# A fused FFN, linear attention, FFN kernel: norm work moved on GpSimd, the shared up product in another bank, attention rows in another order

## The chip, the core and the metric

The kernel runs on one core of a Trainium2 chip. The metric is the device time of one execution in microseconds (us). Engines are TensorE (PE, its weight loads PEld), VectorE (DVE), ScalarE (ACT), GpSimd (POOL) and SyncE (SP).

## What is computed

4096 tokens of 128 numbers go through three residual blocks, each on the layer-normed input:

```python
x = x + 0.5 * ffn(layernorm(x))      # 16 experts of width 64, top 4 of 2 groups, and a shared expert
x = x + attention(layernorm(x))      # 16 heads of 8, random features exp(proj - norm), 64 of them
x = x + 0.5 * ffn(layernorm(x))      # same weights as the first

# in the FFN, for a token
y = sum_e combine[e] * (silu(x @ w_gate[e]) * (x @ w_up[e])) @ w_down[e]
y = y + (silu(x @ sw_gate) * (x @ sw_up)) @ sw_down
# in attention, for a batch of 256 tokens and a head
out = q' (k'^T v) / (q' sum(k') + 1e-6);  then out @ w_out + b_out
```

## The kernel before

x stays in SBUF from the first load to the store. Each engine has its own hand-written program; they meet only at counting semaphores (a wait for n credits), so the order of the work is the order of the calls in each engine's program.

**FFN** (called twice, `f0` 0 and 8). Eight chunks of 512 tokens: chunk 0 written out, chunks 1 to 5 a hardware loop, 6 and 7 written out. A chunk has nine blocks j: 0 to 7 are pairs of experts, 8 is the shared expert (`BLOCKS` 9, `PAIRS` 8). For each block TensorE makes a gate product (into `pG[:, j % 2]`, for block 8 into T0), an up product (into `pU[:, j % 2]`, for block 8 into pC), for pairs a broadcast of the combine weights into pC (L1228), and a down product of the block three before into pY. The large products are three passes (hi x hi, hi x lo, lo x hi: L1131 to L1133). ScalarE does silu (L579, L582), VectorE `weighted = pC * silu` (L891) and `gated = up * weighted` (L903), ScalarE rounds it to `gated_hi`, GpSimd makes `gated_lo = gated - gated_hi` (`lo_part`, L426), which the down product needs. Blocks 6, 7 and 8 of a chunk have their down products in blocks 0, 1, 2 of the next.

Woven in is the work for chunks ahead. Statistics of x for a later chunk at block 8 on VectorE (L741, L746); then GpSimd makes rstd (a power, L378) and shift (L387) in block 0 of the next chunk, in chunk 0 in block 1, each time after `lo_part`; ScalarE makes xn from them at block 1 (`ln_apply`, L505), chunk 0 at block 2; TensorE transposes xn (L1139) at the end of block 2 (3 in chunk 0), and makes logits at block 5; ScalarE does their sigmoid at block 6 (a table load before it and one behind it, before silu 7); VectorE does the routing in small steps and ends with combine_s (L869) at block 7; TensorE transposes that (L1156) between gate and up product of block 0, and ScalarE copies it to combine_t. Chunks 6 and 7 have no xn, logits or sigmoid.

**Attention.** 16 rows a of 256 tokens; rows 0, 1 and 12 to 15 written out, 2 to 11 a loop. Row a works on three rows at once: k and q features of row a (k units and q units on TensorE into pG, L1327 and L1336; exponentials on ScalarE, L641 and L648), kv product, output and projection of row a - 1 (L1371, L1383, L1390, L1396), and for row a + 1 the qkv product made at the end of the row before (L1295), its hi and lo split and squares (`qk_hi`, `qk_lo`), norms (L626, L628, on VectorE L1012, L1014), and transposes of the k and q stacks (L1302) that `stack_copy` moves out of T0 (ScalarE) and T1 (VectorE). The next qkv product writes the same T0 and T1. Credits: a feature unit waits for the exponential of the unit two before.

The waits of the shared expert and of a chunk's first up product before the change:

```python
if j == PAIRS:
    pe.wait_ge(s_used, m0 + (j + S_CREDIT))                   # all eight weighted
elif prev or j >= 2:
    pe.wait_ge(gated_done, n0 + (before + 1 + Q_CREDIT))      # the bank's last reader
...
if prev:                                                      # ahead of pC, j == 0
    pe.wait_ge(gated_done, n0 + Q_CREDIT)                     # all nine of the chunk before
```

## Time and profile before

| what | us |
|---|---|
| median of 3 runs (626.87 to 627.18) | 627.1 |
| profiled execution | 623.51 |
| its span | 621.7 |
| PE busy | 529.8 (85%) |
| DVE busy | 406.9 (65%) |
| ACT busy | 405.1 (65%) |
| POOL busy | 253.9 (41%) |
| idle of PE ahead of the shared up product in pC, x10 (behind `weighted`) | 10.2 |
| idle of PE ahead of the transposes of xn into T, x52 (behind xn on ACT) | 13.3 |
| idle of PE ahead of the transposes of o, x64 (behind o_sb) | 13.6 |
| idle of PE ahead of the qkv products, x64 (behind x_t) | 7.1 |

All parts are of one profiled execution. Busy is the time in which an engine runs an instruction; matmuls overlap in the record, so a row's duration is longer than its step. An idle time in square brackets stands ahead of the instruction, with what ended it. The x counts are instructions, not waits.

### The profile page before, as it was taken

Reading aid. Unit: us, or ns where it says so; the run is one execution under the profiler, and the core shown is the slowest. Engines: PE = TensorE matmul, PEld = TensorE weight load, DVE = VectorE, ACT = ScalarE, POOL = GpSimd, SP = SyncE. Lnnn points to the kernel's source line nnn. Section 1 sums busy time; section 2 is a strip of 40 time slices with the busy share of each in tenths; the row PEclk is TensorE's granted clock in tenths of the full one; section 3 lists DMA queues with packets and bytes.
Section 4 is the critical chain, followed back from the end, with each engine's and each line's share of the span. In section 5 each row is a group of like instructions: output and inputs, shape, how many; then the busy total and the mean of one; then the engine's idle time right before and its main releaser. Section 6 shows DMA issues by size and latency. Waiting matters only on the chain.

```text
span 621.7 us, 11835 instructions
## 1 busy us (share of the span) xinstructions
PE 529.8 (85%) x3280; PEld 400.2 (64%) x3280; DVE 406.9 (65%) x1251; ACT 405.1 (65%) x820; POOL 253.9 (41%) x287
## 2 busy tenths in 40 slices
PE   1498998899999787888988889958998999989996
PEld 0366776676778565666766667635676776767884
DVE  3786876777767645655565555557776877776853
ACT  3467666766665446777777777746667676776553
POOL 2356455464555431112122121213455555464554
PEclk9999999999999989999999999978999999999999
DMA  6300000000000000000000000000000000000000
GB/s 199 107 3 1 0 0 1 0 0 0 1 0 2 1 0 1 2 3 0 0 0 0 0 0 2 1 2 2 1 2 17 17 0 17 17 0 17 18 0 34
DMA packets 5934, 7.22 MB, mean 12 GB/s; under 512 B 904, under 2 KB 5392, under 8 KB 5904
## 3 DMA queue, kind: packets, MB, share of 16 engines
q1 hardware_dynamic: 5472, 5.10, 2.7%
q10 hardware_dynamic: 432, 1.77, 0.8%
q8 instruction: 13, 0.21, 0.1%
q14 instruction: 17, 0.14, 0.1%
HBM read 4.77 MB, written 2.10 MB: 11 GB/s over the span
## 4 chain that ended last, share of the span: by engine, by line
PE 38%; ACT 11%; issue 7%; DVE 6%; POOL 1%; ACTq 1%; POOLq 0%; DVEq 0%
PE pU L1350 3%; PE T L1302 3%; PE T L1295 2%; PE pG L1131 2%; PE pG L1133 2%; PE pG L1132 2%; PE pC L1228 2%; PE pG L1336 2%; PE pY L1131 2%; PE pY L1133 2%; PE pY L1132 2%; PE pU L1131 2%; PE pU L1132 2%; PE pU L1133 2%; PE pC L1383 2%
## 5 line engine op out<-in xcount | busy, mean ns | idle before, releaser
L426 POOL TENSOR_TENSOR gated_lo<-gated,gated_hi 128x512 fp32r<-128x512 f32 x144 | 185.9, 1291 | 192.6 <-ACT gated_hi L498 192.6
L891 DVE TENSOR_TENSOR weighted<-pC,silu_g 128x512 f32<-128x512 f32 x128 | 88.1, 688 | 91.6 <-ACT silu_g L579 61.9
L579 ACT ACTIVATE silu_g<-pG 128x512 f32<-128x512 f32 x128 | 76.3, 596 | 73.9 <-PE pG L1133 70.1
L498 ACT ACTIVATE gated_hi<-gated 128x512 fp32r<-128x512 f32 x144 | 90.2, 626 | 14.3 <-DVE gated L903 13.6
L903 DVE TENSOR_TENSOR gated<-pU,weighted 128x512 f32<-128x512 f32 x128 | 88.5, 691 | 6.8 <-DVE weighted L891 3.1
L1131 PE MATMUL pY<-gated_hi,w_hi 128*128 128x512 f32 x144 | 56.6, 393 | 2.0 <-POOL gated_lo L426 2.0
L1133 PE MATMUL pY<-gated_hi,w_lo 128*128 128x512 f32 x144 | 56.4, 392 | 0.0
L1131 PE MATMUL pG<-x_hi,w_hi 128*128 (+1 forms) x128 | 56.3, 440 | 0.0
L1132 PE MATMUL pY<-gated_lo,w_hi 128*128 128x512 f32 x144 | 56.3, 391 | 0.0
L1228 PE MATMUL pC<-combine_t,sel_r 128*128 128x512 f32 x128 | 52.2, 408 | 3.2 <-ACT combine_t L498 2.4
L465 POOL TENSOR_TENSOR X<-X,bout_rows 128x256 f32 (+1 forms) x16 | 11.6, 726 | 101.8 <-DVE X L1041 101.8
L648 ACT ACTIVATE silu_g<-pG 128x512 f32<-128x512 f32 x64 | 38.5, 602 | 21.4 <-PE pG L1336 21.4
L1131 PE MATMUL pU<-x_hi,w_hi 128*128 (+1 forms) x128 | 52.1, 407 | 0.0
L1133 PE MATMUL pG<-x_hi,w_lo 128*128 (+1 forms) x128 | 51.0, 398 | 0.0
L1132 PE MATMUL pG<-x_lo,w_hi 128*128 (+1 forms) x128 | 50.9, 398 | 0.0
L1133 PE MATMUL pU<-x_hi,w_lo 128*128 (+1 forms) x128 | 50.8, 397 | 0.0
L1132 PE MATMUL pU<-x_lo,w_hi 128*128 (+1 forms) x128 | 50.7, 396 | 0.0
L1302 PE MATMUL T<-ident,stack 128*104 128x128 f32 x256 | 33.4, 273 | 2.2 <-DVE stack L1014 1.2
L641 ACT ACTIVATE exp_k<-pG 128x512 f32<-128x512 f32 x64 | 34.7, 602 | 0.2 <-PE pG L1327 0.2
L1228 PEld LDWEIGHTS pC<-combine_t,sel_r 128*128 128x128 f32 x128 | 24.1, 189 | 15.1 <-ACT combine_t L498 4.1
L1131 PEld LDWEIGHTS pY<-gated_hi,w_hi 128*128 128x128 f32 x144 | 27.2, 189 | 9.5 <-POOL gated_lo L426 3.7
L505 ACT ACTIVATE xn<-X,shift,rstd 128x128 f32 (+1 forms) x48 | 19.8, 482 | 18.4 <-POOL shift L387 18.4
(157 smaller groups left out, 1109.4 us busy)
## 6 DMA issues: line engine op xcount, KB each, us to landing
X<-x_dram SPq DMA_DIRECT2D x8, 256.0 KB, 2.7
out_dram<-X SPq DMA_DIRECT2D x8, 256.0 KB, 2.1
exp_k<-wall_dram ACTq DMA_DIRECT2D x1, 576.0 KB, 4.9
silu_g<-wall_dram ACTq DMA_DIRECT2D x1, 576.0 KB, 6.2
gated<-wall_dram ACTq DMA_DIRECT2D x1, 576.0 KB, 10.3
sel_raw<-pair_sel_dram SPq DMA_DIRECT2D x4, 128.0 KB, 8.3
wqkv_sb<-wqkv_dram SPq DMA_DIRECT2D x1, 192.0 KB, 2.9
rf_raw<-rft_dram SPq DMA_DIRECT2D x12, 2.0 KB
```

Of the source, the lines that this page charges most:

```text
L426: nc.gpsimd.tensor_tensor(gated_lo[:, j % 3], gated[:, j % 3], gated_hi[:, j % 3].bitcast(F32), ALU.subtract).then_inc(gated_lo_done, 1)
L498: return nc.scalar.activation(o, i, ACT.Copy)
L579: nc.scalar.activation(silu_g[:, j % 4], pG[:, j % 2], ACT.Silu).then_inc(silu_done, 1)
L641: nc.scalar.activation(exp_k[:, cols], pG[:, u % 2], ACT.Exp, scale=NF ** -0.5).then_inc(exp_done, 1)
L648: nc.scalar.activation(exp_q[:, u * CT:(u + 1) * CT], pG[:, u % 2], ACT.Exp, scale=NF ** -0.5).then_inc(exp_done, 1)
L891: tt(weighted[:, j % 2], pC[:], silu_g[:, j % 4], ALU.mult).then_inc(s_used, 1)
L903: tt(gated[:, j % 3], up, factor, ALU.mult).then_inc(gated_done, 1)
L1131: nc.tensor.matmul(o, w_h, x_h, start=start, stop=False)
L1132: nc.tensor.matmul(o, w_h, x_l, start=False, stop=False)
L1133: return nc.tensor.matmul(o, w_l, x_h, start=False, stop=stop)
L1228: nc.tensor.matmul(pC[:], sel_r[:, j * P:(j + 1) * P], combine_t[:], start=True, stop=True).then_inc(c_ready, 1)
L1302: last = nc.tensor.transpose(bank[0:STACK, i * BT + t * P:i * BT + (t + 1) * P], stack[:, 2 * QG * t + 2 * s + i, :].bitcast(F32), ident[:])
```

## The change

On GpSimd, rstd and shift come ahead of `lo_part` in their block. On TensorE and VectorE the shared up product uses `pU[:, 0]`; the waits for the bank are by its last readers: block j for `gated` j - 2, block 0 for all nine `gated` of the chunk before, block 1 for eight. The wait ahead of pC goes. In attention, TensorE makes the first two k units of row a + 1 at the end of row a, ahead of the qkv product of row a + 2, and q unit 0 ahead of the k-stack transposes; ScalarE does the exponentials of k units 0 and 1 ahead of `qk_hi`, o_sb ahead of k unit 2's exponential and the norms behind it, and the copy of x_t ahead of q unit 3's exponential. VectorE's order of attention is as before.

```diff
 # GpSimd, ffn
                     for j in range(BLOCKS):
+                        if j == (0 if prev else 1) and nxt2:
+                            rstd_of(c + (2 + ln0), TILES)
+                            shift_of(c + (2 + ln0), TILES, c + shift0(f0))
                         if j >= 1:
                             lo_part(n0 + (j - 1), j - 1)
                         elif prev:
                             lo_part(n0 - 1, BLOCKS - 1)
-                        if j == (0 if prev else 1) and nxt2:
-                            rstd_of(c + (2 + ln0), TILES)
-                            shift_of(c + (2 + ln0), TILES, c + shift0(f0))
...
 # ScalarE, attention
             def row(a, p):
-                if has(a, 1):
-                    qk_hi(a + 1, 0)
-                    qk_hi(a + 1, 1)
                 if has(a, 0):
                     k_features(a, 0)
                     k_features(a, 1)
                 if has(a, 1):
-                    norms(a + 1)
+                    qk_hi(a + 1, 0)
+                    qk_hi(a + 1, 1)
                 if has(a, -1):
                     o_copy(a - 1)
                 if has(a, 0):
                     k_features(a, 2)
+                if has(a, 1):
+                    norms(a + 1)
+                if has(a, 0):
                     k_features(a, 3)
                     q_features(a, 0)
...
                     kv_copy(a)
+                if has(a, 2):
+                    x_t_copy(a + 2)
+                if has(a, 0):
                     q_features(a, 3)
                 if has(a, 1):
                     stack_copy(a + 1, 0)
-                if has(a, 2):
-                    x_t_copy(a + 2)
...
 # VectorE, ffn
+                        up = pU[:, j % 2]
                         if j < PAIRS:
                             dve.wait_ge(s_used, m0 + (j + 1 + S_CREDIT))
-                            up, factor = pU[:, j % 2], weighted[:, j % 2]
+                            factor = weighted[:, j % 2]
                         else:
                             dve.wait_ge(silu_done, n0 + (j + 1 + SILU_CREDIT))
-                            up, factor = pC[:], silu_s[:]
+                            factor = silu_s[:]
...
 # TensorE, ffn
-                        if j == PAIRS:
-
-                            pe.wait_ge(s_used, m0 + (j + S_CREDIT))
-                        elif prev or j >= 2:
-                            pe.wait_ge(gated_done, n0 + (before + 1 + Q_CREDIT))
+                        if j >= 2:
+                            pe.wait_ge(gated_done, n0 + (j - 2 + 1 + Q_CREDIT))
+                        elif prev:
+
+                            pe.wait_ge(gated_done, n0 + ((0 if j == 0 else -1) + Q_CREDIT))
...
-                                if prev:
-
-                                    pe.wait_ge(gated_done, n0 + Q_CREDIT)
...
 # TensorE, attention
+            def first_k_units(a):
+                pe.wait_ge(qk_even_ready, 2 * a + 1)
+                k_unit(a, 0)
+                k_unit(a, 1)
+
             def row(a, p):
-                if has(a, 0):
-
-                    pe.wait_ge(qk_even_ready, 2 * a + 1)
-                    k_unit(a, 0)
-                    k_unit(a, 1)
...
                 if has(a, -1):
                     transpose_o(a - 1)
+                if has(a, 0):
+
+                    pe.wait_ge(qk_even_ready, 2 * a + 2)
+                    q_unit(a, 0)
                 if has(a, 1):
                     transpose_k_stack(a + 1)
                 if has(a, 0):
-
-                    pe.wait_ge(qk_even_ready, 2 * a + 2)
-                    q_unit(a, 0)
                     kv_product(a, 0, p)
...
                     transpose_kv(a)
+                if has(a, 1):
+                    first_k_units(a + 1)
                 if has(a, 2):
                     qkv_product(a + 2)
...
             pe.wait_ge(rf_ready, 2)
+            first_k_units(0)
             attention(pe, row)
```

## Rows read from the trace of the kernel before

**Rows 1.** busy time by stage: stretch, length, busy us (instructions), clock, DMA share, GB/s

```profile
492.43:517.43 25.00, 22.82 (x109) 17.46 (x108) 18.28 (x56) 17.25 (x33) 13.26 (x13) 1.00 0.03 10
572.70:593.50 20.80, 20.80 (x95) 17.04 (x94) 16.20 (x46) 11.79 (x23) 11.32 (x10) 1.00 0.04 14
306.64:317.75 11.11, 9.68 (x101) 7.26 (x99) 6.43 (x21) 8.23 (x21) 2.27 (x4) 1.00 0.00 0
```

**Rows 2.** timeline of a loop chunk of FFN 2, TensorE: start, us, instruction [idle before]

```profile
495.19 0.50 PE L1131 MATMUL pC<-x_hi,w_hi 128*128 x1 [1.03 <-DVE weighted L891]
...
497.53 0.48 PE L1131 MATMUL pU<-x_hi,w_hi 128*128 x1
...
499.14 0.50 PE L1228 MATMUL pC<-combine_t,sel_r 128*128 128x512 f32 x1
...
505.34 0.66 PE L1139 MATMUL T<-ident,xn 128*128 128x128 f32 x4 [1.15 <-ACT xn L505]
```

**Rows 3.** timeline of the same stretch, VectorE, ScalarE and GpSimd

```profile
494.44 0.69 DVE L891 TENSOR_TENSOR weighted<-pC,silu_g 128x512 f32<-128x512 f32 x1 [1.77 <-ACT silu_g L579]
...
496.28 0.23 DVE L869 TENSOR_TENSOR combine_s<-combine,combine_s 128x64 fp32r<-128x64 f32 x1
496.43 0.68 DVE L903 TENSOR_TENSOR gated<-pC,silu_s 128x512 f32<-128x512 f32 x1
...
497.81 1.11 ACT L498 ACTIVATE combine_t<-T 32x128 fp32r<-32x128 f32 x4 [1.28 <-PE T L1156]
...
498.28 0.38 DVE L746 BATCH_NORM_AGGREGATE meanvar<-stats 128x2 f32<-128x6 f32 x4 [0.16 <-DVE stats L741]
...
501.38 0.63 ACT L498 ACTIVATE gated_hi<-gated 128x512 fp32r<-128x512 f32 x1 [0.33 <-DVE gated L903]
...
501.84 1.03 POOL L378 TENSOR_TENSOR rstd<-vareps,minus_half 128x4 f32<-128x4 f32 x1
...
503.64 1.65 ACT L505 ACTIVATE xn<-X,shift,rstd 128x128 f32 x4 [1.62 <-POOL shift L387]
```

**Rows 4.** timeline of FFN 2 at the start of chunk 7

```profile
592.13 0.69 DVE L903 TENSOR_TENSOR gated<-pC,silu_s 128x512 f32<-128x512 f32 x1 [0.21 <-PE pC L1133]
...
593.26 0.48 PE L1131 MATMUL pU<-x_hi,w_hi 128*128 128x512 f32 x1
```

**Rows 5.** timeline of FFN 2 in chunk 6, and the line view of L785

```profile
576.57 1.29 POOL L426 TENSOR_TENSOR gated_lo<-gated,gated_hi 128x512 fp32r<-128x512 f32 x1 [0.30 <-ACT gated_hi L498]
...
577.35 0.58 DVE L785 TENSOR_TENSOR pair_sums<-sfc 128x48 f32<-128x48 f32 x1
...
L785 DVE TENSOR_TENSOR pair_sums<-sfc x16: 198/200/584, 21.1 to 577.3; 128x48 f32<-128x48 f32 x16
```

**Rows 6.** timeline of FFN 2 in chunk 0, TensorE

```profile
432.90 0.63 PE L1139 MATMUL T<-ident,xn 128*128 128x128 f32 x4 [0.73 <-ACT xn L505]
```

**Rows 7.** timeline of one attention row

```profile
309.62 0.48 PE L1336 MATMUL pG<-qk_r,rf_r 104*128 104x256 f32 x2
...
310.14 0.60 ACT L648 ACTIVATE silu_g<-pG 128x512 f32<-128x512 f32 x1 [0.51 <-PE pG L1336]
...
312.39 1.55 PE L1295 MATMUL T<-wqkv_sb,x_t 128*128 128x384 f32 x4 [0.51 <-ACT x_t L498]
...
313.41 0.38 ACT L498 ACTIVATE stack<-T 128x256 fp32r<-128x256 f32 x1 [1.16 <-PE T L1295]
...
316.30 0.26 ACT L628 ACTIVATE norm<-ln_n 128x64 f32<-128x64 f32 x1
...
317.09 0.66 PE L1383 MATMUL pC<-ident,o_sb 128*128 128x128 f32 x4 [0.92 <-ACT o_sb L498]
...
317.58 1.04 PE L1302 MATMUL T<-ident,stack 128*104 128x128 f32 x8
```

**Rows 8.** timeline of the first attention row

```profile
236.31 0.93 PE L1327 MATMUL pG<-rf_r,qk_r 104*128 104x256 f32 x4
...
237.08 0.38 ACT L621 ACTIVATE squares<-T 128x256 f32<-128x256 f32 x1
```

More of the change, by code:

```diff
@@ L1188, in chunk @@
                             pe.wait_ge(scores_ready, f + 2)
+                        up = pU[:, j % 2]
                         if j < PAIRS:
-                            gate, up = pG[:, j % 2], pU[:, j % 2]
+                            gate = pG[:, j % 2]
                             if prev or j >= 2:
@@ L1196, in chunk @@
                         else:
-                            gate, up = T0[:], pC[:]
+                            gate = T0[:]
                             if prev:
```

## The prediction

> **What bounds the kernel now.** I read the table of busy time by stage first [rows 1], then the timeline of a loop chunk of the second FFN engine by engine, then one attention row in the same way. They give three things. A chunk of the FFN loop lasts 25.00 us. A chunk near the end, with the same 89 matmuls of 512 columns but no norm and no gating scores for a chunk two ahead, lasts 20.80 us and TensorE is busy all of it at a granted clock of 1.00; one such matmul therefore moves TensorE on by about 0.23 us. An attention row lasts 11.11 us with no engine full. So TensorE is the bound in the FFN where nothing is waited for, and the loop chunk is 4 us longer because of short extra products and two stalls. In the timeline of TensorE [rows 2] the stalls are: 1.03 us ahead of the shared up product (pC, 495.19), and 1.15 us ahead of the transposes of xn (505.34). Both idle times are counted from the modelled end of the matmul before, which is 0.16 us later than its slot, so the delays are 1.19 and 1.31 us.
>
> **Why these stalls are there.** The shared up product lies in pC, and pC is free only when VectorE has read it for `weighted` 7, at 494.44; that instruction waited 1.77 us for silu 7, which stands behind a table load on ScalarE [rows 3]. The xn transposes wait for ScalarE's xn (503.64 to 505.29), which waited 1.62 us for GpSimd's shift; GpSimd began the power for rstd at 501.84, though the last statistics were there at 498.66 [rows 3]. It stood behind the `gated_lo` split of the last block of the chunk before.
>
> **Shared up product in pU.** It now waits for `gated` 6, which is ahead of `weighted` 7 on VectorE, so it starts 1.19 us earlier, at 494.00. Not all of that is kept. The next chunk's first up product uses the same bank, and now waits for all nine `gated` of the old chunk: the ninth ends at 497.11 [rows 3]. TensorE gets there like this: six matmuls and a short transpose bring it to the next gate at 495.5, three more to 496.2; the combine transpose must wait for combine_s, ready at 496.51; the up product then starts at 497.2 instead of 497.53. Of the 1.19 us only 0.33 are left: VectorE's chain silu 7, weighted 7, gated 7, combine_s, gated 8 is late next. But six matmuls later comes the first broadcast product (pC, 499.14 now). It also waited for combine_t, copied by ScalarE from 497.81 to 498.92; with the combine transpose 0.9 us earlier that is ready at 498.0, and pC starts at 498.57. **Gain 0.57 us.** Where no table load lies at the end of a chunk the new wait costs nothing: gated 8 ended at 592.82 and the up product came at 593.26 [rows 4], cover 0.44 us; if that cover were gone it would cost what it overran, twice in each FFN at most.
>
> **Norm scale and shift first on GpSimd.** Four instructions change places with a split, nothing is added. The statistics end at 498.66 as before, because they hang on gated 8. From the start of the power to the start of xn is 1.80 us (501.84 to 503.64), and the small addition ahead of it is 0.32, so shift allows xn from about 500.85. ScalarE has xn behind gated_hi 0 (501.38 now, 0.57 earlier after the change), done at 501.4. So xn runs 501.4 to 503.1, and TensorE, without a stall, gets to the transposes at 503.4 instead of 505.34: 503.4 is pC at 498.57 and 21 matmuls. The wait is gone, with 0.3 us in hand. What is put behind on GpSimd is the split of block 8: it starts when shift is done, about 500.65, and takes 1.30 (the length in [rows 5]), to 501.95; its down product comes at 502.7 (three matmuls ahead of the xn transposes), cover 0.7 us. The split of block 0 follows at once to 503.25; its down product is a block later. Sum of both edits in one loop chunk: 505.34 minus 503.4, **1.94 us**.
>
> One thing takes back a little. In [rows 5] VectorE's addition of two SBUF operands (pair_sums) began at 577.35 and lasted 0.58 us; it ended at 577.93, 0.07 us after GpSimd's split ended at 577.86, where the other 15 of its kind have a median of 0.20. After the change the split of block 0 runs at 501.95 to 503.25, just where the pair_sums of a loop chunk want to start (502.1). I let them wait until 503.3, which starts VectorE's unbroken stretch of blocks 2 to 5 about 0.3 us late; the x_lo at the stretch's end is wanted by the logits about when it is done, and has moved 0.2 us further forward than TensorE has, so I let 0.1 us of the 0.3 reach TensorE. I take 1.85 us a loop chunk. The Trainium skill, in "SBUF — State Buffer", section "SBUF: two separate sides", says that VectorE and GpSimd share a port pair as an exclusive lock, held for a whole instruction, also where VectorE reads two SBUF inputs against a GpSimd operation that reads SBUF. By that rule the wait is certain wherever the two meet, and the chunk's gain would be 1.85; without it 1.94. The trace agrees [rows 5].
>
> FFN sum: five loop chunks of 1.85 = 9.25. Chunk 0 of each FFN has 0.73 us of the xn wait [rows 6], a delay of 0.89; there the split of block 0 is put behind the norm work and holds the first down product by 0.4, so 0.5. The start of chunk 6, where pC had no slack of its own, gives 0.35. That is 10.1 for one FFN, **20.2 us** for two.
>
> **Attention.** In [rows 7] the k-stack transpose of a row starts at 317.58; the one before it lies 11.10 us earlier, at 306.48. The cycle: TensorE works to the end of the row, waits 0.51 us for the x_t copy, starts the qkv product at 312.39; 3.91 us later ScalarE does the norms' second step (316.30), after the splits, squares and their sum; 0.89 us after that the k-stack transpose could start (317.19), but the transpose of o stands in front of it, having waited 0.92 us for o_sb, which ScalarE copies behind the norms. After the change: q unit 0 leaves the stretch behind the k-stack transpose (0.41 less), the two k units join it ahead of qkv (0.76 more). The old stretch from the transpose to qkv is 5.91 us, and 5.27 without its wait (0.51, and 0.13 of modelled end); with 0.41 taken out and 0.76 put in qkv starts 5.62 us after the transpose, at 312.10 instead of 312.39. (A unit's length is that of the pairs in [rows 7, 8] without the pipeline's tail.) ScalarE must have freed the bank by then: q unit 2's exponential starts 0.52 us after its matmul [rows 7], so at 309.7 with q unit 2 0.41 earlier, and frees ScalarE at 310.2; then come kv_t, x_t, the fourth exponential and the stack copy, about 1.65 us together: 311.9, just in time. The k exponentials fill ScalarE's 1.16 us idle ahead of `stack` (313.41 now), to 312.9, before the product is there at 313.12. So the norms come 0.29 earlier, and o_sb, copied before them, no longer holds the transpose of o: another 0.39. Next transpose at 316.01 + 0.89 = 316.90, period 10.42, **0.68 less**; I take 0.65. Bounds: at the low end 0.2 (only the q unit leaves and something takes the rest), at the high end 1.1 (TensorE and ScalarE then have hardly a gap). There are 14 such periods: 9.1 us.
>
> The first row loses. There the k units come behind qkv as before (236.31, [rows 8]), and ScalarE now takes their exponentials first: 236.83 to 237.8, then four steps of 0.28, so that the last squares start at 238.68 instead of 237.08: 1.6 us once. The last two rows have no qkv product and win the q unit's place, about 0.5. Sum: 9.1 - 1.6 + 0.5 = **8.0 us**.
>
> **Total.** 20.2 + 8.0 = 28.2 us. The profiled execution took 623.5 us (span 621.7), so 595.3; the median of the runs is 3.6 us above the profiled one, and so is my forecast: 627.1 - 28.2 = **598.9 us**.
>
> **Rivals.**
> 1. *Attention keeps its period.* The k exponentials or the norms behind k unit 2 slip by what is won (the stack copy has only some 0.2 us in hand). For: three waits of TensorE come within 0.3 us of each other. Then 9.1 is lost: 608.
> 2. *The FFN keeps half.* VectorE's stretch of blocks 2 to 5 or the locked additions become the limit, and a loop chunk wins 1.0. For: VectorE has hardly a break in blocks 2 to 5. Against: that stretch starts with silu 2, which moves with xn. Ten times 0.85 less gain: 607.
> 3. *More in attention*, 1.0 a row: 594.
> 4. *Slower.* The 1.6 us loss of the first row happens in every row, because the k units, which wait for the fourth q exponential, come late and ScalarE, which takes instructions in order, holds the qk splits behind them. 15 rows x 1.6 = 24 us against 20.2 from the FFN and 0.5: 630. It decides from 1.4 us a row on. Against: the fourth exponential ends at 311.4, and k unit 1 is wanted at 311.72.
> 5. *A stall remains instead*: the new wait on `gated` 8 is met late because VectorE is held by the port, and the xn gain alone stays; about 605.
>
> That TensorE, fuller now, would be throttled is spoken against by 20.80 us of full load at clock 1.00.
>
> **Chances.** Forecast 0.56; rival 1 0.14; rival 2 0.10; rival 3 0.08; rival 4 0.06 (a third of it with a cost near 1.4 us a row, so no change); rival 5 0.06. Range 593 to 610: it takes in rivals 1, 2, 3 and 5. Within 0.2% (1.3 us, about what a measurement of this kernel can tell from no change) 0.02; slower 0.04; faster 0.94.
>
> **What would show it.** Right: no idle ahead of the shared up product; the up product of a loop chunk's start waiting for `gated`, about 1 us; no idle ahead of the xn transposes; loop chunks of 23.15 us; attention rows of 10.4 to 10.5; TensorE waiting for norm_split ahead of the k-stack transpose, and not for o_sb. Wrong: loop chunks above 24, rows above 10.9, or ScalarE idle ahead of the k exponentials in the steady rows.

## The result, and the profile after

The changed kernel takes 599.46 us (median of 4 runs, 599.05 to 600.8) where the kernel before, run beside it, takes 626.99 us (626.24 to 627.18). The ratio is 0.9576, 95% interval 0.9541 to 0.961: 27.5 us less. The forecast was 598.9 us, in a range of 593 to 610.

| | before | after |
|---|---|---|
| profiled execution, us | 623.5 | 599.05 |
| its span, us | 621.7 | 597.2 |
| mean granted TensorE clock in it | 0.989 | 0.98 |
| FFN 1, first combine transpose to first k-stack transpose | 204.02 | 192.96 |
| attention, from there to the first combine transpose of FFN 2 | 191.97 | 188.05 |
| FFN 2, from there to the end | 198.18 | 188.56 |
| FFN loop chunk, combine transpose to combine transpose | 25.0 | 23.04 |
| steady attention row, mean of 13 | 11.13 | 10.59 |

The two profiled executions differ by 24.5 us and the medians by 27.5. The other runs of the kernel before that stand beside the experiments have a mean clock of 0.979 in 16 of 18 and take 625.2 to 627.7 us; the one other that has 0.989 takes 623.9, and the one that has 0.986 takes 626.6. So the profiled execution of before was one with less time at the lower clock, and a comparison with it takes some 3 us from the change. That the clock makes all of the 3 us isn't shown.

First the busy time by stage: a loop chunk, chunk 6 and an attention row of the kernel after, with the columns of [rows 1].

```profile
478.23:501.27 23.04, 22.52 (x107) 17.70 (x107) 18.96 (x57) 16.97 (x32) 13.21 (x13) 1.00 0.03 11
547.44:568.77 21.33, 21.12 (x94) 17.27 (x95) 16.78 (x48) 11.84 (x23) 12.10 (x10) 1.00 0.04 14
296.44:306.96 10.52, 9.87 (x99) 7.04 (x99) 6.46 (x22) 8.39 (x21) 2.28 (x4) 1.00 0.00 0
```

A loop chunk now holds 22.5 us of TensorE work in 23.04 us. A row holds 9.87 in 10.52. Chunk 6, counted like this, took 20.9 us before and takes 0.4 us more now; the part on the prediction comes back to it.

The timeline of a loop chunk of FFN 2 after, TensorE (start, us, instruction, idle before it). It answers to [rows 2].

```profile
478.23 0.33 PE L1159 MATMUL T<-ident,combine_s 128*128 128x128 f32 x1 [0.25 <-DVE combine_s L871]
...
478.83 0.50 PE L1134 MATMUL pU<-x_hi,w_hi 128*128 x1 [0.27 <-DVE gated L906]
...
480.33 0.39 PE L1229 MATMUL pC<-combine_t,sel_r 128*128 128x512 f32 x1
...
485.09 0.60 PE L1142 MATMUL T<-ident,xn 128*128 128x128 f32 x4
```

The same stretch after, VectorE, ScalarE and GpSimd. It answers to [rows 3].

```profile
476.10 0.69 DVE L893 TENSOR_TENSOR weighted<-pC,silu_g 128x512 f32<-128x512 f32 x1 [1.77 <-ACT silu_g L579]
...
477.43 0.48 DVE L869 CAST combine_s<-combine 128x64 fp32r<-128x64 f32 x1
...
478.09 0.68 DVE L906 TENSOR_TENSOR gated<-pU,silu_s 128x512 f32<-128x512 f32 x1
...
483.92 0.98 DVE L787 TENSOR_TENSOR pair_sums<-sfc 128x48 f32<-128x48 f32 x1
...
482.45 0.63 ACT L498 ACTIVATE gated_hi<-gated 128x512 fp32r<-128x512 f32 x1 [0.34 <-DVE gated L906]
482.99 1.64 ACT L505 ACTIVATE xn<-X,shift,rstd 128x128 f32 x4
...
476.57 1.29 POOL L426 TENSOR_TENSOR gated_lo<-gated,gated_hi 128x512 fp32r<-128x512 f32 x1 [1.10 <-ACT gated_hi L498]
...
480.42 0.24 POOL L375 TENSOR_SCALAR vareps<-meanvar 128x4 f32<-128x4 f32 x1 [0.89 <-DVE meanvar L748]
480.74 1.03 POOL L378 TENSOR_TENSOR rstd<-vareps,minus_half 128x4 f32<-128x4 f32 x1
...
482.13 0.20 POOL L387 TENSOR_TENSOR shift<-neg_mean,rstd 128x4 f32<-128x4 f32 x1
482.28 2.55 POOL L426 TENSOR_TENSOR gated_lo<-gated,gated_hi 128x512 fp32r<-128x512 f32 x2
```

Both stalls of [rows 2] are gone. The shared up product has no idle ahead of it, though `weighted` 7 still waits 1.77 us for silu 7. In its place stand two short waits, 0.25 us ahead of the combine transpose and 0.27 us ahead of the up product of the next chunk, and the second names `gated`, here `gated` 8. GpSimd begins with the norm as soon as the statistics are there: it now idles 0.89 us for them, where before it came late from a split. ScalarE's xn no longer waits for shift, and ends at 484.63, 0.46 us ahead of its transposes. The shift's old place is taken by two splits in one piece (2.55 us), and `pair_sums` beside them takes 0.98 us.

The attention row after, TensorE, then ScalarE and VectorE around the norms. It answers to [rows 7].

```profile
296.44 1.05 PE L1303 MATMUL T<-ident,stack 128*104 128x128 f32 x8 [0.60 <-DVE stack L1017]
...
301.38 0.72 PE L1328 MATMUL pG<-rf_r,qk_r 104*128 104x256 f32 x4
302.05 1.60 PE L1296 MATMUL T<-wqkv_sb,x_t 128*128 128x384 f32 x4
...
305.37 0.66 PE L1384 MATMUL pC<-ident,o_sb 128*128 128x128 f32 x4
...
306.96 0.84 PE L1303 MATMUL T<-ident,stack 128*104 128x128 f32 x6 [0.60 <-DVE stack L1017]
...
303.08 0.38 ACT L498 ACTIVATE stack<-T 128x256 fp32r<-128x256 f32 x1
...
304.72 0.60 ACT L498 ACTIVATE o_sb<-pU 128x512 f32<-128x512 f32 x1 [0.37 <-PE pU L1372]
305.21 0.59 ACT L641 ACTIVATE exp_k<-pG 128x512 f32<-128x512 f32 x1
305.69 0.35 ACT L626 ACTIVATE ln_n<-n,norm_least 128x64 f32<-128x64 f32 x1
306.07 0.26 ACT L628 ACTIVATE norm<-ln_n 128x64 f32<-128x64 f32 x1
...
304.92 0.67 DVE L1008 TENSOR_REDUCE n<-squares 128x64 f32<-128x512 f32 x1
```

The two k units run right ahead of the qkv product, and neither x_t nor o_sb holds TensorE any more. One wait is left, 0.60 us for the scaled stack: the row is now bound by the chain qkv, stack, squares, n, ln, norm, stack.

### The profile page after: what moved, and what is told of

It is laid out like the page before. It is cut to its first block, busy times and chain, and to the rows that moved or that the text cites. A ratio compares the mean times of both kernels' runs of the same rounds, so it can differ in the third digit from the quotient of the medians.

```text
span 597.2 us, 11839 instructions
## 1 busy us (share of the span) xinstructions
PE 533.4 (89%) x3280; PEld 402.6 (67%) x3280; DVE 415.0 (69%) x1251; ACT 405.3 (68%) x820; POOL 253.4 (42%) x287
## 3 DMA queue, kind: packets, MB, share of 16 engines
q10 hardware_dynamic: 432, 1.77, 0.8%
## 4 chain that ended last, share of the span: by engine, by line
PE 46%; ACT 8%; DVE 6%; issue 4%; POOL 1%; ACTq 0%; POOLq 0%; DVEq 0%
PE T L1303 5%; PE T L1296 4%; PE pU L1351 3%; PE pU L1372 3%; PE pU L1134 2%; PE pG L1134 2%; PE pU L1135 2%; PE pC L1229 2%; PE pU L1136 2%; PE pG L1136 2%; PE pG L1135 2%; PE pY L1134 2%; PE pG L1337 2%; PE pY L1136 2%; PE pY L1135 2%
## 5 line engine op out<-in xcount | busy, mean ns | idle before, releaser
L893 DVE TENSOR_TENSOR weighted<-pC,silu_g 128x512 f32<-128x512 f32 x128 | 88.2, 689 | 63.3 <-ACT silu_g L579 35.8
L498 ACT ACTIVATE gated_hi<-gated 128x512 fp32r<-128x512 f32 x144 | 90.0, 625 | 13.5 <-DVE gated L906 12.8
L1134 PE MATMUL pU<-x_hi,w_hi 128*128 (+1 forms) x144 | 58.7, 408 | 3.1 <-DVE gated L906 3.1
L1135 PE MATMUL pU<-x_lo,w_hi 128*128 (+1 forms) x144 | 57.1, 397 | 0.0
L1136 PE MATMUL pU<-x_hi,w_lo 128*128 (+1 forms) x144 | 56.9, 395 | 0.0
L648 ACT ACTIVATE silu_g<-pG 128x512 f32<-128x512 f32 x64 | 38.3, 599 | 11.1 <-PE pG L1337 11.1
L1303 PE MATMUL T<-ident,stack 128*104 128x128 f32 x256 | 34.6, 278 | 10.5 <-DVE stack L1017 9.6
L641 ACT ACTIVATE exp_k<-pG 128x512 f32<-128x512 f32 x64 | 36.1, 593 | 3.1 <-PE pG L1328 3.1
L1303 PEld LDWEIGHTS T<-ident,stack 128*104 128x104 f32 x256 | 28.2, 132 | 13.9 <-issue 12.7
L1134 PEld LDWEIGHTS pU<-x_hi,w_hi 128*128 128x128 f32 x144 | 27.4, 190 | 11.1 <-DVE gated L906 5.4
```

The lines of the kernel that those rows point to most:

```text
L498: return nc.scalar.activation(o, i, ACT.Copy)
L641: nc.scalar.activation(exp_k[:, cols], pG[:, u % 2], ACT.Exp, scale=NF ** -0.5).then_inc(exp_done, 1)
L648: nc.scalar.activation(exp_q[:, u * CT:(u + 1) * CT], pG[:, u % 2], ACT.Exp, scale=NF ** -0.5).then_inc(exp_done, 1)
L893: tt(weighted[:, j % 2], pC[:], silu_g[:, j % 4], ALU.mult).then_inc(s_used, 1)
L1134: nc.tensor.matmul(o, w_h, x_h, start=start, stop=False)
L1135: nc.tensor.matmul(o, w_h, x_l, start=False, stop=False)
```

## The experiments

Each kernel is the changed one with one thing altered. The medians of the kernel before beside them were 627.07 us (first four kernels) and 626.55 us (last four), 9 runs each. Chunk lengths are counted from combine transpose to combine transpose, row lengths from k-stack transpose to k-stack transpose.

### The norm behind the split again

```diff
                     for j in range(BLOCKS):
-                        if j == (0 if prev else 1) and nxt2:
-                            rstd_of(c + (2 + ln0), TILES)
-                            shift_of(c + (2 + ln0), TILES, c + shift0(f0))
                         if j >= 1:
                             lo_part(n0 + (j - 1), j - 1)
                         elif prev:
                             lo_part(n0 - 1, BLOCKS - 1)
+                        if j == (0 if prev else 1) and nxt2:
+                            rstd_of(c + (2 + ln0), TILES)
+                            shift_of(c + (2 + ln0), TILES, c + shift0(f0))
```

> The changed kernel with GpSimd's order of before (split first, then rstd and shift), the other two parts kept. Theory: xn is late again on TensorE by about 1.35 us in each of ten loop chunks and 0.5 in each chunk 0, so loop chunks of about 24.4 us (23.04 in the changed kernel), the idle time ahead of the xn transposes back, total 599.5 + 14.5 = 614. Rival: the earlier start of the chunk had already moved the split of block 8 and with it the norm work, so the order is worth nothing: 600. The port: pair_sums, which took 0.98 us where it met a split, should be back near 0.20.

Measured 612.24 us (611.62 to 613.62), ratio to the kernel before 0.9762 (0.9747 to 0.9777): 12.8 us more than with the change whole. Loop chunks take 24.1 to 24.3 us, 1.1 to 1.2 more where 1.35 had been expected. The two profiled executions are 14.5 us apart: 12.3 of it lie in the chunks, and 2.4 behind the last combine transpose of FFN 1, where the clock is at half twice, from 202.8 and from 216.4, and once in the changed kernel. The line view, the xn transposes and `pair_sums` (with the number of instructions, busy us, mean ns, idle before and its releasers):

```profile
L1142 PE MATMUL T<-ident,xn 128*128 128x128 f32 x52 | 8.7, 287 | 14.0 <-ACT xn L505 10.2 <-DVE v_ones L999 2.0 <-DVE xn L756 1.9
...
L787 DVE TENSOR_TENSOR pair_sums<-sfc 128x48 f32<-128x48 f32 x16 | 4.0, 251 | 0.0
```

The same two lines of the changed kernel:

```profile
L1142 PE MATMUL T<-ident,xn 128*128 128x128 f32 x52 | 8.0, 274 | 3.3 <-DVE xn L756 1.8 <-DVE v_ones L999 1.4
...
L787 DVE TENSOR_TENSOR pair_sums<-sfc 128x48 f32<-128x48 f32 x16 | 12.1, 757 | 0.0
```

The 10.2 us of waiting for ScalarE's xn come and go with the place of four small GpSimd instructions. `pair_sums` is three times as long with the change, 8.1 us over 16 instructions, and back to its 0.25 us without it. In the changed kernel it takes 0.93 to 1.17 us in each of the ten loop chunks.

### The shared up product in pC again

```diff
-                        up = pU[:, j % 2]
+                        up = pU[:, j % 2] if j < PAIRS else pC[:]
...
-                        if j >= 2:
-                            pe.wait_ge(gated_done, n0 + (j - 2 + 1 + Q_CREDIT))
-                        elif prev:
-
-                            pe.wait_ge(gated_done, n0 + ((0 if j == 0 else -1) + Q_CREDIT))
+                        if j == PAIRS:
+                            pe.wait_ge(s_used, m0 + (j + S_CREDIT))
+                        elif prev or j >= 2:
+                            pe.wait_ge(gated_done, n0 + (before + 1 + Q_CREDIT))
```

> The changed kernel with the shared up product back in pC and the waits of before. Theory: most of the 1.19 us that the bank frees is eaten by the wait for gated 8 and combine_s, so undoing it costs only 0.57 a table-load boundary: 10 x 0.57 + 0.7 = 6.4 us, 606. Rival: the whole 1.19 us is kept, at twelve boundaries: 14 us, 613.5. Idle ahead of the shared up product is back at about 1.03 us ten times, the wait of the next chunk's up product gone.

Measured 608.41 us (605.63 to 608.68), ratio 0.9692 (0.9669 to 0.9714): 9.0 us more. Loop chunks take 23.61 to 23.65 us, 0.58 more than 23.04, and the last of each loop 23.5. The line view has the wait of before again:

```profile
L1134 PE MATMUL pC<-x_hi,w_hi 128*128 x10 | 5.0, 498 | 10.1 <-DVE weighted L893 10.1
```

A wait of 1.0 us at each of ten boundaries was worth 0.58 us, not 1.0: the rest is taken by the next waits in the row, as the prediction's 0.57 had it. That isn't yet the 9.0 us, where 6.4 had been expected. In the profiled executions, 9.2 us apart, the ten loop chunks lose 5.4 us and the two chunks 0 lose 2.2, while the two chunks 6 win 0.8, so 6.8 lie in the chunks. The other 2.4 lie behind the last combine transpose of FFN 1 (35.82 us for 33.39), with the clock at half twice, from 207.6 and from 214.4. That they belong to the edit isn't shown.

This kernel is also the norm edit alone in the FFN, and the one above the bank alone. From 25.0 us a chunk they win 1.4 and 0.8; together 1.96, so 0.2 us is counted twice.

### Attention rows in the order of before

The functions `row` of ScalarE and TensorE are those of before; the FFN keeps the change. TensorE's part, cut:

```diff
             def row(a, p):
+                if has(a, 0):
+                    pe.wait_ge(qk_even_ready, 2 * a + 1)
+                    k_unit(a, 0)
+                    k_unit(a, 1)
...
+                if has(a, 1):
+                    transpose_k_stack(a + 1)
                 if has(a, 0):
                     pe.wait_ge(qk_even_ready, 2 * a + 2)
                     q_unit(a, 0)
-                if has(a, 1):
-                    transpose_k_stack(a + 1)
...
-                if has(a, 1):
-                    first_k_units(a + 1)
                 if has(a, 2):
                     qkv_product(a + 2)
```

> The changed kernel with TensorE's and ScalarE's attention order of before. Theory from the two traces: 0.54 us a row kept over 13 rows, 0.35 at the end, 3.5 lost in the first row (1.8 by ScalarE's order, 1.65 by a lower granted clock), so attention as a whole gives 3.9 us and this kernel takes 603.4. Rival: the first row's loss is chance, attention gives the 8.0 us of the forecast: 607.5. Rows of 11.1 us, first row 8.5.

Measured 604.95 us (602.86 to 606.3), ratio 0.9645 (0.9622 to 0.9667). Rows take 11.1 us. So the new order is worth 5.5 us by medians, and the FFN edits the other 22.1. In the profiles of this kernel and the changed one the attention stage takes 193.9 and 188.05 us, 5.8 apart. Both have a stretch at half clock in the first rows, 3.4 us here and 6.8 in the changed kernel.

### ScalarE's old order in row 0 alone

```diff
             def row(a, p):
+                first_row = isinstance(a, int) and a == 0
+                if first_row:
+                    qk_hi(a + 1, 0)
+                    qk_hi(a + 1, 1)
                 if has(a, 0):
                     k_features(a, 0)
                     k_features(a, 1)
-                if has(a, 1):
+                if has(a, 1) and not first_row:
```

> The changed kernel, but in attention's row 0 alone ScalarE does the splits and squares (qk_hi) ahead of the first two k exponentials, as before the change. Theory: these exponentials waited 2.90 us for the k units and held the splits; with them goes 1.8 us, and since TensorE then has no long idle time its granted clock doesn't fall to 0.50 in the first row, another 1.65: 599.5 - 3.4 = 596. Rival 1: the clock falls at that place whatever the order is, only 1.8 is won: 597.7. Rival 2: the delay comes from TensorE's order, nothing is won: 599.5.

Measured 596.56 us (596.08 to 597.58, 5 runs), ratio 0.9522 (0.9509 to 0.9535). The first row, ScalarE, in the changed kernel and then in this one:

```profile
226.13 1.08 ACT L641 ACTIVATE exp_k<-pG 128x512 f32<-128x512 f32 x2 [2.90 <-PE pG L1328]
227.10 0.39 ACT L498 ACTIVATE stack<-T 128x256 fp32r<-128x256 f32 x1
```

```profile
225.70 0.38 ACT L498 ACTIVATE stack<-T 128x256 fp32r<-128x256 f32 x1 [1.62 <-PE T L1300]
...
226.75 0.39 ACT L498 ACTIVATE stack<-T 128x256 fp32r<-128x256 f32 x1 [0.39 <-PE T L1300]
...
227.29 1.09 ACT L641 ACTIVATE exp_k<-pG 128x512 f32<-128x512 f32 x2
```

In the changed kernel ScalarE stands 2.90 us and waits for k products, though the qkv product, begun at 223.99, could be split from about 224.8 (an estimate: in the second kernel the first split starts 0.85 us behind the start of that product). The first row falls from 10.27 to 8.81 us (8.46 in before). And the row behind it falls from 12.53 to 10.38. The busy time by stage for rows 0 and 1, after and then this kernel (the third figure from the right is the granted clock):

```profile
220.64:230.91 10.27, 6.29 (x34) 4.35 (x35) 4.14 (x10) 5.52 (x14) 1.55 (x3) 0.91 0.01 2
230.91:243.44 12.53, 11.78 (x92) 7.98 (x93) 5.33 (x18) 8.14 (x20) 1.56 (x3) 0.80 0.00 0
```

```profile
221.50:230.31 8.81, 6.00 (x34) 4.17 (x35) 4.24 (x10) 5.63 (x14) 1.56 (x3) 1.00 0.00 0
230.31:240.69 10.38, 9.63 (x93) 6.53 (x93) 5.34 (x18) 8.14 (x20) 1.56 (x3) 1.00 0.01 2
```

The first row's loss of order is 1.5 us, and 2.1 more lie in row 1, where TensorE had the clock at half (1.2 GHz) from 229 to 236 in the changed kernel and at full here. That the two go together isn't shown, and two kernels speak against it: the one with the rows of before had its clock at half from 229.2 to 232.6, at the start of its row 1 (12.43 us, 10.88 before the change), and so did the last kernel below, though both have ScalarE's old order in row 0.

These 3.6 us are more than the 3.0 between the two profiled spans. Chunk 0 of FFN 2 gives 0.3 more, and 1.0 is lost ahead of attention (193.96 us for 192.96), in code that is the same in both: the clock is at half from 208.8 there instead of from 205.1.

### ScalarE's old order with TensorE's new one

```diff
             def row(a, p):
+                if has(a, 1):
+                    qk_hi(a + 1, 0)
+                    qk_hi(a + 1, 1)
                 if has(a, 0):
                     k_features(a, 0)
                     k_features(a, 1)
                 if has(a, 1):
-                    qk_hi(a + 1, 0)
-                    qk_hi(a + 1, 1)
+                    norms(a + 1)
                 if has(a, -1):
                     o_copy(a - 1)
...
                 if has(a, 1):
                     stack_copy(a + 1, 0)
+                if has(a, 2):
+                    x_t_copy(a + 2)
```

> The changed kernel with ScalarE's attention order of before and TensorE's new one. Theory: ScalarE's order carries the attention gain; with the norms back ahead of o_sb, q unit 0 now also stands behind the transpose of o, so the k-stack transpose comes 0.4 us later than before the change: rows of about 11.5 us instead of 10.58, 13 x 0.9 = 12 us lost, 1.8 won in the first row: 609.5. Rival: TensorE's order carries it, rows stay near 10.6 and the total near 598 to 600.

Measured 612.71 us (608.27 to 614.88), ratio 0.9763 (0.9721 to 0.9806), mean clock 0.967 to 0.983. Most rows take 11.2 to 11.35 us; three with a stretch at half clock take 12.7 to 12.9. TensorE's timeline has a wait of before again:

```profile
300.43 0.66 PE L1382 MATMUL pC<-ident,o_sb 128*128 128x128 f32 x4 [0.92 <-ACT o_sb L498]
```

TensorE's new order on its own wins nothing in a row, 0.1 to 0.2 us are lost; the gain needs ScalarE's new order. Which of its three moves gives it wasn't tried apart; the wait that is back is the one for o_sb, which ScalarE here copies behind the norms again.

### TensorE's old order with ScalarE's new one

```diff
             def row(a, p):
+                if has(a, 0):
+                    pe.wait_ge(qk_even_ready, 2 * a + 1)
+                    k_unit(a, 0)
+                    k_unit(a, 1)
...
-                if has(a, 1):
-                    first_k_units(a + 1)
                 if has(a, 2):
                     qkv_product(a + 2)
```

> The changed kernel with TensorE's attention order of before and ScalarE's new one: what the fourth rival of the prediction described, k units made behind the qkv product while ScalarE wants their exponentials ahead of the splits. Theory: the first row's 1.8 us loss then happens in every row, on top of the 11.1 us of before less what the earlier o_sb gives (0.4): rows of about 12.4 us, 599.5 + 14 x 1.8 = 625. Rival: the qkv product is started early enough by the earlier x_t copy to hide it, rows of 11.1: 607.

Measured 644.53 us (643.49 to 645.62), ratio 1.0291 (1.0268 to 1.0315): slower than the kernel before. Rows at full clock, then a stretch of 17 us with less (busy time by stage), and ScalarE in such a row (timeline):

```profile
303.80:316.43 12.63, 9.90 (x99) 7.05 (x99) 6.41 (x22) 8.23 (x20) 2.28 (x4) 1.00 0.01 1
316.43:328.89 12.46, 9.81 (x98) 7.13 (x99) 6.42 (x22) 8.23 (x20) 2.28 (x4) 1.00 0.00 0
333.00:350.00 17.00, 14.05 (x134) 10.72 (x126) 7.66 (x27) 10.87 (x27) 3.01 (x5) 0.90 0.00 0
```

```profile
311.69 1.08 ACT L641 ACTIVATE exp_k<-pG 128x512 f32<-128x512 f32 x2 [2.09 <-PE pG L1328]
312.66 0.39 ACT L498 ACTIVATE stack<-T 128x256 fp32r<-128x256 f32 x1
```

This is the prediction's fourth rival, made on purpose: k units that come behind the qkv product, and a ScalarE that takes their exponentials ahead of the splits. It costs 1.4 us a row against the kernel before at full clock (12.55 for 11.13; the rival's price was 1.6), and 2.0 against the change. 14 rows of 2.0 would be 28 of the 45 us. The rest goes with the clock, a mean of 0.88 from 220 to 455 us where the changed kernel has 0.96 in its attention: nine of the 13 steady rows hold a stretch at half clock and take 13.8 to 15.3 us, together 16 us more than nine rows of 12.5. The 625 us that had been expected left this out. So the two orders work only as a pair, and the change has both.

### The route split one block earlier

With both stalls gone, the first thing that holds TensorE at a boundary is combine_s (0.25 us, in the timeline after), and VectorE makes it between `gated` 7 and `gated` 8. Its inputs are there a block earlier.

```diff
                                 route_guard(f + 1, steps)
                                 route_inverse(f + 1, steps)
                                 route_weights(f + 1, steps)
-                            if j == 7:
                                 route_split(f + 1, steps)
```

> The changed kernel with VectorE's combine_s (two small instructions) moved from behind gated 7 to behind the routing weights at block 6, where VectorE waits 1.77 us for silu 7. Theory: VectorE's chain behind silu 7 is what is left of the boundary stall; it gets 0.65 us shorter, TensorE's waits for combine_s (0.25) and for gated 8 (0.27) go, and each of the twelve table-load boundaries wins 0.6: loop chunks of 22.45 us, total 599.5 - 7.2 = 592.3. Rival: the combine weights' copy to combine_t or the norm chain is late next, and less than 0.2 a boundary is won: 597 or more.

Measured 592.31 us (590.95 to 592.84, 5 runs), ratio 0.9449 (0.9431 to 0.9467). Loop chunks take 22.2 to 22.4 us. The timeline, TensorE, GpSimd and VectorE:

```profile
473.96 0.27 PE L1158 MATMUL T<-ident,combine_s 128*128 128x128 f32 x1
...
474.29 0.19 PEld L1133 LDWEIGHTS pU<-x_hi,w_hi 128*128 128x128 f32 x1 [0.43 <-DVE gated L906]
...
470.27 1.33 POOL L426 TENSOR_TENSOR gated_lo<-gated,gated_hi 128x512 fp32r<-128x512 f32 x1 [3.19 <-ACT gated_hi L498]
...
470.49 1.16 DVE L869 CAST combine_s<-combine 128x64 fp32r<-128x64 f32 x1
471.68 0.23 DVE L871 TENSOR_TENSOR combine_s<-combine,combine_s 128x64 fp32r<-128x64 f32 x1
...
473.56 0.68 DVE L906 TENSOR_TENSOR gated<-pU,silu_s 128x512 f32<-128x512 f32 x1
```

combine_s is ready 2 us ahead of its transpose and no wait is left there. `gated` 8 is still what comes last for the up product: it ends at 474.24, and the product starts at 474.29, 0.33 us behind the combine transpose (0.60 in the changed kernel, 0.02 in chunk 6 of the kernel before). So of the wait for `gated` 8 about half is left.

The conversion that begins combine_s (L869) takes 1.16 us here. It started 0.22 us behind a GpSimd split and ended 0.05 us after it, like `pair_sums` above, though it reads one SBUF tensor and not two. 12 of its 16 take 1.16 to 1.22 us, the other four, which meet no split, 0.20. Here that lies in the time in which VectorE waited 1.77 us for silu 7, of which 0.31 us are left. In the changed kernel the conversion meets a split as well: it starts at 477.43 and ends at 477.91, 0.05 us behind the split that began at 476.57, so it takes 0.48 us for 0.20, and so it did before the change. The difference of 0.28 us stands in the chain for which TensorE waits at the boundary. How much of the 7 us is due to it wasn't tried apart.

### Both improvements

The kernel of the section above with ScalarE's old order in row 0.

> x_split6 and x_row0 in one kernel. Theory: they lie in different stages, so the gains add: 7.2 + 2.9 us, 589.4. Rival: the lower granted clock comes back somewhere else as the stages shift in time, and 1.5 to 3.5 us of it are lost: 591 to 593.

Measured 589.27 us (588.81 to 590.23, 5 runs), ratio 0.9407 (0.939 to 0.9423). It is the fastest, 10.2 us below the changed kernel, and by the medians the two gains add (7.2 and 2.9). Stage by stage they don't quite. Row 0 takes 8.82 us, as it should, but row 1 takes 11.86 where the kernel with row 0 alone took 10.38, because the clock was at half from 226.2 to 229.6 (busy time by stage, row 1):

```profile
226.37:238.23 11.86, 11.12 (x93) 7.61 (x93) 5.33 (x18) 8.14 (x20) 1.57 (x3) 0.86 0.01 1
```

So the rival of the expectation came true in part. Against the kernel with the split alone 2.3 us are won in attention and 0.6 in chunk 0 of FFN 2 (22.63 for 23.26), which there began with 4.9 us at half clock and here with none. That the medians add to 0.1 us is partly luck.

## Why the prediction came out as it did

**The total.** Forecast 28.2 us of gain, measured 27.5, from 20.2 + 8.0 where the medians show 22.1 + 5.5. The profiled executions give 11.06 and 9.62 us for the two FFNs, 20.7, and 3.9 for attention; they differ in clock as well, so the two parts are known to some 1.5 us. The FFN gave more than forecast and attention less; the near hit of the total is partly these two against each other. It also rests on adding the 3.6 us between the median and the profiled execution: that went with the clock (0.989 for 0.979), and the changed kernel's profiled execution had the common clock of the others. Without it the forecast would have been 595.3.

**FFN, the shared up product.** In the loop chunks the steps came as put. The new wait on `gated` 8 is there (0.27 us), the combine transpose waits for combine_s (0.25 us), and with the transpose between them they are the wait of about 1 us that the prediction named as a sign. The bank's value is 0.58 us a chunk where 0.57 stood, when the norm work is already moved; alone it is 0.8. From the up product to pC the forecast had 1.37 us (1.50 measured), from there to the xn transposes 4.83 (4.76).

**FFN, the norm first.** The chain came as put: the wait for xn is gone at all loop chunks, with 0.46 us in hand (0.3 forecast). The split of block 8 held no down product in the loop. In chunk 0 the split of block 0 did, as put: the down product waits 0.49 us for `gated_lo` at 36.03 and 0.37 at 417.58, where 0.4 stood.

**The port.** `pair_sums` began at 483.92 and ended at 484.90, 0.07 us after the second split (482.28 plus 2.55), the same distance as in [rows 5]. The Trainium skill, in "SBUF — State Buffer", section "SBUF: two separate sides", has the pair of ports as an exclusive lock for a whole instruction, where VectorE has two SBUF inputs against a GpSimd operation that reads SBUF. By that rule the wait comes in every such chunk, and the trace agrees: a mean of 757 ns for 251, and 0.93 us or more in every loop chunk. What missed is what I let it cost. 0.1 us a chunk had been put on TensorE, and a loop chunk won 1.96 us where 1.85 was forecast and 1.94 without that toll. No wait of TensorE stands behind `pair_sums`: a loop chunk has only the two at its start, behind combine_s and `gated` 8, and VectorE waits 1.77 us for silu 7 ahead of both, which is room enough for 0.8 us; that this is where it goes isn't shown. What the forecast left out is another VectorE step that a split holds: the conversion to combine_s, by some 0.28 us in every loop chunk, before the change as after. It stands directly ahead of the combine transpose.

**Chunks 0 and 6.** From chunk 0's to chunk 7's combine transpose the FFNs won 10.3 and 9.6 us for a forecast of 10.1 each. The sum hides three terms that missed. The loop chunks gave 9.7 for 9.25. Chunk 0 gave 1.0 and 0.4 for 0.5: the second began with 4.6 us at half clock, where in the profile of before that had ended by 0.1 us into the chunk, and in the kernel with ScalarE's old order in row 0, which has 0.9 us of it, the chunk takes 23.14 us for 23.47. And chunk 6, from which 0.35 us of gain had been forecast, became longer by 0.40 and 0.44. Its start, before and then after:

```profile
572.35 0.27 PE L1156 MATMUL T<-ident,combine_s 128*128 128x128 f32 x1
572.37 0.48 PE L1131 MATMUL pU<-x_hi,w_hi 128*128 128x512 f32 x1
```

```profile
547.44 0.30 PE L1159 MATMUL T<-ident,combine_s 128*128 128x128 f32 x1 [0.35 <-DVE combine_s L871]
547.95 0.50 PE L1134 MATMUL pU<-x_hi,w_hi 128*128 128x512 f32 x1 [0.21 <-DVE gated L906]
```

The up product now starts 0.51 us behind the combine transpose and 0.02 before, and in this chunk no later step gives that back. With the shared up product in pC chunk 6 takes 20.91 us again, and chunks 5 and 6 together 44.44 us for 44.46: the bank wins nothing at this boundary.

The first FFN has 0.8 us more behind the combine transpose of chunk 7. That goes with the clock. Its stretch at half begins 17.8 us behind that transpose and 21.5 us in the profile of before, and the part took 33.4 and 34.2 us. Of four other kernels with the FFN code of the changed one, the one whose stretch begins 18 us behind takes 33.3 us, and the three where it begins 21.6 to 22.4 us behind take 34.3.

**Attention, the period.** This term was too large: 10.59 us a row for 10.42 to 10.45. The qkv product comes 5.61 us after the transpose (forecast 5.62), and the next transpose 0.89 after the norm, as put. The step that failed is the middle one. 3.91 us from qkv to norm was carried over from before and became 4.02. The third k exponential, which the new order puts ahead of the norms, runs at 305.21; n is ready at 305.59, and the norms' first step starts at 305.69. That makes the rows of 10.52. In the row before it, of 10.61 us, the same step is later still: n is ready at 295.00, the norms start at 295.17, behind the exponential of 294.69, and qkv to norm is 4.09. The rows lie between 10.52 and 10.64, but for the last of the 13 (10.81). No run has the third exponential behind the norms, so this rests on reading two rows. 14 rows at 0.54 us are 7.6 us, not 9.1.

**Attention, the ends.** The first row lost 1.81 us (1.6 forecast, by the mechanism that was put), the last two won 0.35 (0.5). So the sum by order is 7.6 - 1.8 + 0.35 = 6.1 us, near the 5.5 to 5.8 of the experiment. In the profiled executions only 3.9 are seen, because row 1 ran at half clock for its first part (12.53 us for 10.88); the forecast had nothing for that, and spoke of the clock under full load alone.

**The rivals.** Attention kept 5.5 of its 8.0 us by the medians, so rival 1 is out, and the FFN gave all of it, which puts out 2 and 5. Rival 4 is a true mechanism, but not of this change: it needs TensorE's old order. At the point that the prediction named for it TensorE has no wait: the k units run from 301.38, and the fourth exponential (L648) is at 300.90 to 301.52 on ScalarE.

## What to carry to other kernels

An instruction that starts late behind independent work in its engine's own program is the first thing to look for: four tiny GpSimd instructions behind a 1.3 us split held TensorE by over 1 us a chunk. Price a removed wait by what is late next, never by its own length (1.0 us of idle was worth 0.58 us), and then look at that next one: here it was a 0.7 us step that could go a block earlier, for another 7 us. When two engines' orders are changed as a pair, neither half need be good alone (5.5 us won together, 8 and 40 lost with one half, part of them by the clock), and a written-out first or last iteration may want the old order.

## What the runs showed of the hardware

- One kernel has more than one mean granted clock: 0.979 in most runs of the kernel before (625.2 to 627.7 us), 0.986 in one (626.6), 0.989 in two (623.5 and 623.9). The two with the highest clock are the shortest, 3 us off the median.
- Where a stretch at half clock falls is worth as much as a small edit: the part of FFN 1 behind chunk 7's combine transpose takes 33.3 to 33.4 us, 34.2 to 34.3 or, with two such stretches, 35.8.
- The clock fell to half in rows 0 and 1 of some kernels and stayed full in others whose work there differs by little: in the changed kernel from 229 to 236 us, in the one with ScalarE's old order in row 0 not at all, in the last kernel, with the same rows, from 226.2 to 229.6. In the kernel with TensorE's old order, where TensorE was busy 183 of 235 us in attention (168 of 189 in the changed one), it fell again and again. What decides it stays open.
- An addition of 48 numbers a partition on VectorE took 0.98 us for 0.20 beside GpSimd's splits, and a conversion of 64 numbers, with one input, 0.48 or 1.16 for 0.20, with no idle time ahead of either: such a wait counts as busy time in the profile, and no view of idle time finds it.
